# Refined attention: the two layers over the scores in eight smaller TensorE tiles, with units of twice the groups

**Profile.** One profiled execution on the slowest core, in us unless ns is written; L12 is line 12 of the kernel. 1 busy time (PEld: TensorE's weight loads), 2 busy tenths in 40 slices (PEclk: granted clock), 3 DMA queues, 4 the chain that ended last, 5 costly groups with the idle time before them and its releaser, 6 DMA issues. The chain is left out here.

```text
span 2650.6 us, 33669 instructions
## 1 busy us (share of the span) xinstructions
PE 2315.4 (87%) x11509; PEld 1110.5 (42%) x11509; DVE 1712.3 (65%) x3246; ACT 1289.2 (49%) x2028; POOL 548.7 (21%) x727
## 2 busy tenths in 40 slices
PE   6999989999949388998889898979989898896998
PEld 4433334333338343444344433534344444335443
DVE  6677757776641466775847566567857566574677
ACT  4654536554424143665735537327656547274221
POOL 0000000000043353332413223433413223141000
PEclk9999989999969699999989899989999999998999
DMA  3000000000063223222212131132212230311443
GB/s 102 19 1 1 1 0 0 0 1 0 1 176 117 67 64 102 55 56 72 56 54 73 43 92 29 40 99 67 62 52 64 55 82 20 92 33 63 97 98 80
DMA packets 134954, 144.78 MB, mean 55 GB/s; under 512 B 28624, under 2 KB 106096, under 8 KB 132336
## 3 DMA queue, kind: packets, MB, share of 16 engines
q1 hardware_dynamic: 132752, 138.59, 19.3%
q0 software_dynamic: 2048, 4.20, 0.5%
HBM read 50.85 MB, written 20.59 MB: 27 GB/s over the span
## 5 line engine op out<-in xcount | busy, mean ns | idle before, releaser
L1631 ACT ACTIVATE work<-work 128x1024 f32<-128x1024 f32 (+24 forms) x304 | 281.2, 932 | 468.6 <-DVE work L1716 467.1
L1676 POOL TENSOR_TENSOR arena<-arena,score_tab 128x512 f32<-128x512 f32 (+27 forms) x384 | 363.2, 948 | 545.4 <-PE ps L1563 545.3
L1716 DVE TENSOR_TENSOR work<-ps,hid_tab 128x512 f32<-128x512 f32 (+30 forms) x768 | 352.9, 510 | 176.5 <-PE ps L1563 173.4
L641 ACT ACTIVATE ca_p<-ca_s,exp_shift 128x1024 f32<-128x1024 f32 x256 | 271.4, 1110 | 251.2 <-PE ca_s L584 251.2
L1563 PE MATMUL ps<-arena,kron 64*128 64x512 f32 (+24 forms) x1216 | 319.2, 604 | 81.7 <-DMA arena<-xT 73.9
L1573 PE MATMUL ps<-work,kron 128*64 128x512 f32 (+24 forms) x1216 | 307.2, 584 | 51.4 <-DVE mx L1726 42.5
L1549 PE MATMUL ps<-kT,qs 128*128 128x512 f32 (+7 forms) x768 | 290.0, 504 | 12.7 <-DVE qs L1705 5.3
L653 DVE TENSOR_TENSOR ca_acc<-ca_acc,ca_p 128x1024 f32<-128x1024 f32 x192 | 233.1, 1214 | 72.1 <-ACT ca_p L641 65.1
L584 PE MATMUL ca_s<-qT,kT 64*128 64x512 f32 x1024 | 258.9, 625 | 3.9 <-PEq L67 3.6
L595 PE MATMUL ca_o<-ca_p,V 128*64 128x512 f32 x1024 | 247.5, 605 | 0.0
L1588 PEld LDWEIGHTS ps<-ident,arena 128*128 128x128 f32 x1152 | 137.8, 150 | 203.3 <-issue 151.8
(11 more groups left out here) (276 smaller groups left out, 3009.0 us busy)
## 6 DMA issues: line engine op xcount, KB each, us to landing
arena<-stage SPq DMA_DIRECT2D x80, 256.0 KB, 3.5
arena<-xT SPq DMA_DIRECT2D x80, 256.0 KB, 3.5
wb<-expert_weights SPq DMA_DIRECT2D x32, 512.0 KB, 6.3
queries<-arena SPq DMA_DIRECT2D x16, 512.0 KB, 3.5
stage<-queries SPq DMA_DIRECT2D x14, 512.0 KB, 4.3
arena<-stage SPq DMA_DIRECT2D x16, 224.0 KB, 3.1
arena<-xT SPq DMA_DIRECT2D x16, 224.0 KB, 3.1
second_weights<-second SPq DMA_DIRECT2D x1, 3472.0 KB, 15.5
```

Source lines behind the costliest of these rows:

```text
L641: nc.scalar.activation(probs[n % RING][:, :], S[n % 2][:, :], ACT.Exp, bias=room[:, a:a + 1]).then_inc(exp_made, 1)
L1631: nc.scalar.activation(h2, h2, ACT.Gelu).then_inc(gelu_made, 1)
L1676: last = nc.gpsimd.tensor_tensor(f, f, score_tab[:, start:start + w], op=ALU.add)
L1716: last = nc.vector.tensor_tensor(hs(n)[:, a * BANK + i * w:a * BANK + i * w + w], hp(m, a)[:, i * w:i * w + w], hid_tab[:, start:start + w ...
```

**Starting point.**

| what | us |
|---|---|
| TensorE busy, whole span | 2315.4 (87%) |
| VectorE busy | 1712.3 (65%) |
| ScalarE busy | 1289.2 (49%) |
| GpSimd busy | 548.7 (21%) |
| TensorE in the refined attention, beside the two layers: scores (L1549) | 290.0 |
| transposes (L1588) | 201.5 |
| product with V (L1598) | 130.8 |
| output projection (L1606) | 31.8 |

**Computes.**

```python
scores = einsum("bhid,bhjd->bhij", q, k) / sqrt(64)          # 16 heads
kerple = -softplus(log_p) * log1p(softplus(log_a) * |i - j|) # per head
combined = concat([scores over heads, kerple over heads])    # 32 numbers for each (i, j)
hdn = gelu(combined @ w1 + b1)                               # w1: 32 x 32
refined = hdn @ w2 + b2                                      # w2: 32 x 16, back to heads
weights = softmax(where(causal, scores + kerple + refined, -inf))
out = (weights @ v) @ w_o
```

**Modification.** A unit takes twice the groups (2m), in pairs (i, u). The first layer is eight matmuls of 32 rows x 64 columns: row tile r holds two queries x 16 heads, its result goes to bank r, and u chooses the upper or lower 64 PSUM partitions. The second layer is eight matmuls of 64 rows x 32 columns, u choosing the rows and one of two banks. A unit fills banks 0 to 3; an entry takes one pair of them, and the semaphore for their reading is one for each pair. The gelu is two instructions for a unit, each on half of it. LAG is 2 steps instead of 4, a unit may be followed by two entries, transposes have two banks instead of three, and the groups of a tile's softmax are cut in other sizes. The table of kerple sums has its lower half shifted by one group.

```diff
@@ first_experts: the table @@
-                last = nc.tensor.matmul(to[:, 0:hi - lo], w1k[0:64, :], hid_tab[0:64, lo:hi], start=True, stop=True)
+                later = max(lo, QR)
+                nc.tensor.matmul(to[0:64, 0:hi - lo], w1k[0:2 * H, 0:64], hid_tab[0:2 * H, lo:hi], start=True, stop=True)
+                last = nc.tensor.matmul(to[64:128, later - lo:hi - lo], w1k[0:2 * H, 0:64], hid_tab[0:2 * H, later - QR:hi - QR],
+                                        start=True, stop=True)
...
-SLOTS = 6
+SLOTS = 3
...
-    LAG = 4
+    LAG = 2
...
-        m = chunks[k][-1][2]
+        m = 2 * chunks[k][-1][2]
         return TILES[k] * P + QR * (g // m * m + m)
...
-    units = [(k, g, m, at, min(w, width(k, g) - at)) for k in range(NT) for g4 in range(0, NG, 4)
-             for at, w, m in chunks[k] for g in range(g4, g4 + 4, m)]
+    span = [max(4, 2 * chunks[k][-1][2]) for k in range(NT)]
+    units = [(k, g, m, at, min(w, width(k, g) - at)) for k in range(NT) for first in range(0, NG, span[k])
+             for at, w, m in chunks[k] for g in range(first, first + span[k], 2 * m)]
...
-    sizes = [(4, 4, 5, 3) if length[k] > 6 * P else (4, 4, 4, 4) if length[k] > BANK else (7, 6, 3) if length[k] > 2 * P else (10, 6) if length[k] > P else (NG,)
+    sizes = [(4, 4, 4, 4) if length[k] > 5 * P else (8, 8) if length[k] > BANK else (6, 6, 4) if length[k] > 2 * P else (12, 4) if length[k] > P else (NG,)
...
-    behind = [LAG + (4 if length[k] > BANK else 5 if length[k] > P else 6) for k in range(NT)]
+    behind = [LAG + (2 if length[k] > BANK else 3) for k in range(NT)]
...
-            if may_add(k):
-                add_entry()
+            for _ in range(2):
+                if may_add(k):
+                    add_entry()
...
-        rp = bank(4)
-        z = lambda t: bank(5 + t % 3)
+        rp = lambda u: bank(4 + u)
+        z = lambda t: bank(6 + t % 2)
...
@@ TensorE, hidden @@
-                for a in range(QA):
-                    half = slice(64 * a, 64 * a + 64)
-                    last = nc.tensor.matmul(hp(m, a)[:, 0:groups * w].rearrange("p (g w) -> p g w", g=groups), kron1[half, :],
-                                            F(n)[half, :, :], start=True, stop=True)
+                for r in range(QP):
+                    if r % 2 == 0 and used[m][r // 2]:
+                        pe.wait_ge(hp_read[r // 2], used[m][r // 2])
+                    pair = slice(2 * H * r, 2 * H * (r + 1))
+                    for u in range(2):
+                        last = nc.tensor.matmul(hp(r)[64 * u:64 * u + 64, 0:groups * w].rearrange("p (g w) -> p g w", g=groups),
+                                                kron1[pair, 0:64], F(n)[pair, u, :, :], start=True, stop=True)
                 last.then_inc(h_made, 1)
@@ TensorE, refine @@
-                pe.wait_ge(gelu_made, n + 1)
+                pe.wait_ge(gelu_made, 2 * n + 2)
...
-                for a in range(QA):
-                    last = nc.tensor.matmul(rp[64 * a:64 * a + 64, 0:w], kron2[:, 0:64], hs(n)[:, a * BANK:a * BANK + w],
-                                            start=True, stop=True)
+                for r in range(QP):
+                    for u in range(2):
+                        last = nc.tensor.matmul(rp(u)[2 * H * r:2 * H * (r + 1), 0:w], kron2[64 * u:64 * u + 64, 0:2 * H],
+                                                hs(n)[64 * u:64 * u + 64, r * BANK:r * BANK + w], start=True, stop=True)
@@ ScalarE, gelu @@
-                act.wait_ge(hp_read, 2 * (place[m] + 1))
-                h2 = hs(n).rearrange("p (a w) -> p a w", a=QA)[:, :, 0:w]
-                nc.scalar.activation(h2, h2, ACT.Gelu).then_inc(gelu_made, 1)
+                for x in range(2):
+                    act.wait_ge(hp_read[x], used[m][x] + 1)
+                    h2 = hs(n)[:, 2 * BANK * x:2 * BANK * (x + 1)].rearrange("p (a w) -> p a w", a=2)[:, :, 0:w]
+                    nc.scalar.activation(h2, h2, ACT.Gelu).then_inc(gelu_made, 1)
@@ VectorE, hidden @@
-                for a in range(QA):
+                for r in range(QP):
                     for i in range(groups):
-                        start = ORIGIN - (TILES[k] * P + QR * (g + i) + QR // QA * a) + at
-                        last = nc.vector.tensor_tensor(hs(n)[:, a * BANK + i * w:a * BANK + i * w + w], hp(m, a)[:, i * w:i * w + w],
+                        start = ORIGIN - (TILES[k] * P + QR * (g + 2 * i) + 2 * r) + at
+                        last = nc.vector.tensor_tensor(hs(n)[:, r * BANK + i * w:r * BANK + i * w + w], hp(r)[:, i * w:i * w + w],
                                                        hid_tab[:, start:start + w], op=ALU.add)
-                    last.then_inc(hp_read, 1)
+                    if r % 2:
+                        last.then_inc(hp_read[r // 2], 1)
```

More of the change, by code:

```diff
@@ L1058, in _ @@
             for of, lo, hi in table:
-                nc.vector.tensor_scalar(hid_tab[:, lo:hi], of[:, 0:hi - lo], b1k[:, 0:1], None, op0=ALU.add).then_inc(kerple_dve, 1)
+                nc.vector.tensor_scalar(hid_tab[:, max(lo, QR):hi], of[:, max(lo, QR) - lo:hi - lo], b1k[:, 0:1], None, op0=ALU.add).then_inc(kerple_dve, 1)
             dve.wait_ge(experts_in, 48)
@@ L1346 @@
 NG = 16
-QA, QQ = 2, 4
+QA, QQ, QP = 2, 4, 4
 ORIGIN = N
@@ L1366, in load_kerple @@
             for a in range(QA):
-                lo = 64 * a + H * q
-                sp.dma_start(kron1[lo:lo + H, cols], w1[0:H, :]).then_inc(loaded, 16)
+                r = QQ * a + q
+                sp.dma_start(kron1[H * r:H * (r + 1), HID * (r % 2):HID * (r % 2 + 1)], w1[0:H, :]).then_inc(loaded, 16)
             sp.dma_start(w1k[H * q:H * (q + 1), cols], w1[H:2 * H, :]).then_inc(loaded, 16)
-            sp.dma_start(kron2[cols, H * q:H * (q + 1)], w2).then_inc(loaded, 16)
+            sp.dma_start(kron2[cols, H * (q % 2):H * (q % 2 + 1)], w2).then_inc(loaded, 16)
             sp.dma_start(b1[cols, :], ins["L1_attn_b1"].rearrange("(m a) -> m a", a=1)).then_inc(loaded, 16)
@@ L1384, in refined_attention @@
     nc = core.nc
-    LAG = 4
-    f_in = core.signals("f_in0 f_in1")
-    (q_in, q_spread, s_made, hp_read, h_made, gelu_made, r_made, padded, kerple_added, f_made, max_step,
+    LAG = 2
+    f_in, hp_read = core.signals("f_in0 f_in1"), core.signals("hp_read0 hp_read1")
+    (q_in, q_spread, s_made, h_made, gelu_made, r_made, padded, kerple_added, f_made, max_step,
      max_made, p_made, inverted, p_normed, z_made, z_out, pv_made, oT_out, y_made, x_step, x_done) = core.signals(
-        "q_in q_spread s_made hp_read h_made gelu_made r_made padded kerple_added f_made max_step "
+        "q_in q_spread s_made h_made gelu_made r_made padded kerple_added f_made max_step "
         "max_made p_made inverted p_normed z_made z_out pv_made oT_out y_made x_step x_done")
@@ L1448, in may_add @@
         K, f = entries[entry][0:2]
-        if entry and entry == entry0[K] and len(steps) < entry_step[-1] + 7:
+        if entry and entry == entry0[K] and len(steps) < entry_step[-1] + 4:
             return False
@@ L1474, in refined_attention @@
             ends[last] = (k, lo, hi)
-            rate = 2 if hi == NG else 1
+            rate = 4 if hi == NG else 2
             held[last] = max(0, turned - last - LAG)
@@ L1481, in refined_attention @@
             lo = hi
-        blocks = [(begin + 2 + jb // 3, k, jb) for jb in range(length[k] // P)]
+        blocks = [(begin + 1 + jb // 4, k, jb) for jb in range(length[k] // P)]
         value_blocks += blocks
@@ L1489, in refined_attention @@
     spread_at = {max(entry_step[entry0[k]] - 1, entry_step[entry0[k] - 1] + 1): k for k in range(1, NT)}
-    zeroed = [(k, g) for k, g, m, at, w in units if at + w == width(k, g) for g in range(g, g + m) if width(k, g) < length[k]]
+    zeroed = [(k, g) for k, g, m, at, w in units if at + w == width(k, g) for g in range(g, g + 2 * m) if width(k, g) < length[k]]
     refined_at = {m + LAG: n for n, m in enumerate(unit_step)}
@@ L1505, in F @@
             k, g, m, at, w = units[n]
-            return rows[:, g:g + m, base[k] + at:base[k] + at + w]
+            return rows[:, g:g + 2 * m, base[k] + at:base[k] + at + w].rearrange("p (i u) w -> p u i w", u=2)
         row = lambda k, g: rows[:, g, base[k]:base[k] + width(k, g)]
-        hs = lambda n: work[:, n % SLOTS, :]
+        hs = lambda n: work[:, 2 * (n % SLOTS):2 * (n % SLOTS) + 2, :].rearrange("p x w -> p (x w)")
         oT = lambda k: rows[:, HG:HG + NP, base[k]:base[k] + P]
-        front = [m for m in range(len(steps)) if steps[m]]
-        place = {m: i for i, m in enumerate(front)}
-        hp = lambda m, a: bank(2 * (place[m] % 2) + a)
-        rp = bank(4)
-        z = lambda t: bank(5 + t % 3)
+        uses, half_of, used = [0, 0], {}, {}
+        newer = 1
+        for m, step in enumerate(steps):
+            if step and step[0] == "H":
+                used[m] = tuple(uses)
+                uses = [uses[0] + 1, uses[1] + 1]
+                newer = 1
+            elif step:
```

(36 more changed lines are left out.)

**Forecast.** TensorE was taken to set the pace. Of about 313 us leaving it, some 185 us would reach the end, with both engines near 77% busy over a stage of about 1400 us: 2465 us, range 2370 to 2610.

**Effect.** Slower: a run takes 6.9% more time than it did.

The changed kernel takes 2833.58 us (2823.43 to 2840.2) against 2649.58 us: a ratio of 1.0686, with a 95% interval of 1.0644 to 1.0728. It is slower by some 184 us.

A forecast was written before the change was run, and what follows sets the result against it.

The forecast's parts named there:

- the two layers would halve: First and second layer on TensorE, 319.2 and 307.2 us: both halve if eight tiles overlap as two do now.
- TensorE and VectorE would then be equally loaded: From 1650 to 1900 us, TensorE's 222 us of work become some 167, while VectorE's 162 stay.
- both would run some 77% busy: From 1650 to 1900 us, both engines near 77% busy: that stretch takes 216 us instead of 250, 13.5% less.
- That eight tiles run together: In both layers' matmuls, eight tiles overlap as two do now, so the same streaming serves twice the groups.
- The fear that only two tiles would overlap: Rival in both layers: float passes block the queue, both layers double, about 3100 us; chance of slower overall 0.14.
- price of 3100 us: Time if only two tiles overlap: a double unit needs 16 records at 0.26 us instead of 8.
- That 313 us leave TensorE: Both layers halve, so about 313 us leave TensorE, of which some 185 us reach the end.
- That the coarser buffers cost little: First layer fills all four banks, next unit waits half by half, two transpose banks; within the 77% busy, not priced separately.

**Why the prediction was wrong.**

It said that the two layers would halve, that TensorE and VectorE would then be equally loaded, and that both would run some 77% busy, so that the kernel would go from 2650 to 2465 us. It took 2833.58 us (ratio 1.0686, 1.0644 to 1.0728).

**The main cause.** A unit of twice the groups fills all four PSUM banks of the first layer, so no second set is left in which TensorE could work on while VectorE reads the first. What that can cost was measured from the other side: the kernel before, cut to one pair of banks for units and entries (the score matmuls, which use the same banks) and otherwise unchanged, took 2878.83 us in its one run, 228 us more, with 213 us of TensorE's time spent waiting for VectorE to read those banks. In the changed kernel TensorE waits 183.9 us for VectorE's additions, which read the first layer's banks; before it waited 7.7 us for them. Its idle time rose by 232.3 us and its busy time fell by 47.9: that is the 184 us. The Trainium skill's page "TensorEngine Tiling (Array Packing)", Restrictions and Gotchas, says that row tiling raises the pressure on PSUM, since different row tiles write to different banks; this case agrees, with four banks for a unit instead of two and the 183.9 us of wait in the trace.

**That eight tiles run together: right, where all eight may start.** The fear that only two tiles would overlap did not come true. (Its price of 3100 us did not follow from its terms either: both layers doubled would add 626 us to 2650.) Sixteen records of 512 columns in eight tiles end within 1.09 us, as four records in two tiles did in 1.08. The lines of the two kernels, with the second layer at 512 columns, before:

```profile
1075.36 1.08 PE L1573 MATMUL ps<-work,kron 128*64 128x512 f32 x4
```

and after:

```profile
1095.54 1.09 PE L1592 MATMUL ps<-work,kron 64*32 64x512 f32 x16
```

The Trainium skill's page "TensorEngine Tiling (Array Packing)", Key Properties, says that different tiles can run matmuls in parallel; with eight of them this trace agrees. But the first layer waits for its banks pair by pair, four tiles for each pair, and then the two halves run one after the other. Two units of the first layer, both at a granted clock of 1.00, show it. In the second one the weights of the last four tiles (PEld, TensorE's weight load) wait until 1693.43 for an addition, and the same 16 records take 2.22 us instead of 1.11:

```profile
1109.39 1.11 PE L1581 MATMUL ps<-arena,kron 32*64 32x512 f32 x16
...
1692.30 2.22 PE L1581 MATMUL ps<-arena,kron 32*64 32x512 f32 x16
...
1693.43 0.21 PEld L1581 LDWEIGHTS ps<-arena,kron 32*64 32x64 f32 x8 [0.92 <-DVE work L1736]
```

**That 313 us leave TensorE: about half of it did.** The two layers fell by 171.5 us, from 626.4 to 454.9. There are 2432 / 16 = 152 units, and at the 1.09 us of full clock two layers would cost some 152 x 2 x 1.09 = 331 us at most, so the tiles themselves are as good as predicted. The other 124 us (or more) went to two things. One is the first layer's wait between its halves: the 76 units of full width are busy 147.0 us in the first layer and 102.6 us in the second, where no such wait stands between the tiles.

```profile
L1581 PE MATMUL ps<-arena,kron 32*64 32x512 f32 x1216 | 147.0, 769 | 88.8 <-DVE work L1736 37.3 <-DVE xT L1716 21.9 <-issue 20.4
L1592 PE MATMUL ps<-work,kron 64*32 64x512 f32 x1216 | 102.6, 738 | 3.5 <-DVE mx L1747 2.8 <-ACT work L1651 0.4
```

The other is the granted clock. In the stretches of the two batch elements (1000 to 1460 us and from 1700 us on) it was 0.95 and 0.94 before and 0.79 and 0.81 after. With the old tiles put back into the same units and banks it was 0.91, so in this schedule it falls with the small tiles; work that the tiles do not touch, the scores, took 290.0 us before, 311.9 us with the old tiles put back and 342.6 us in the changed kernel. In one and the same schedule the small tiles took 142 us from the layers and 63 us from the time (2896.99 to 2833.58).

**That the coarser buffers cost little: the step that failed.** The prediction saw that the next unit waits for VectorE one half of its banks at a time and that the transposes lose a bank, and it then set a busy share of 77% for both engines without pricing that wait from a row. In the changed kernel the waits for the additions alone are 183.9 us, about the whole loss. From 1650 to 1900 us VectorE is busy 144.91 of 250 us, 58%, and TensorE 79% at the lower clock. The new units, banks and schedule with the old tiles cost 247 us (2896.99 us). Smaller parts of that were measured singly: the third transpose bank is worth 43 us in the kernel before; normalising two steps later gives 35 us back in the changed kernel, since VectorE then waits 12.7 instead of 93.1 us for the exponentials while the full banks stand behind it; and a second layer one step later gives 44 us more (2754.17 us). The parts overlap and do not add up to the 247. With the normalising and the second layer both later the kernel is still 104 us slower than before, with 112 us of waits for the additions.

What stays open: how the eight tiles would do with a spare set of banks. Two sets of four would be all eight banks, with none left for the second layer and the transposes; no such kernel was run, so the loss of the second set is priced in the kernel before and not in the changed one. Nor were three other parts of the 247 us measured by themselves: the new sizes of the softmax groups, the second entry after a unit, and one signal for four filled banks instead of two. Why the small tiles go with a lower clock is open too.

**What to carry to other kernels.**

Before a matmul is cut into row tiles, count the PSUM banks: here four row tiles took four banks where two had taken two, and a gain in matmul time (63 us here, at equal units, banks and schedule) can be worth less than the second buffer that it is paid with, between two engines that hand each unit to each other. When two engines become equally loaded, the buffer between them is the resource to price: take one set away in the kernel at hand and measure, which here gave 228 us at once. Then look at what stands ahead of the reading engine in its own queue, since with no bank in reserve a wait of VectorE for exponentials became a wait of TensorE. And where small tiles are to run together, see that they may all start together: here a wait between the two halves of a unit made its first layer take 2.22 us instead of 1.11.

**What the runs showed that was not expected.**

Many short waits did not bring the clock down: with one pair of banks in the kernel before TensorE was idle 497 us of the span (2877.0 - 2380.1), no wait for these banks was longer than 2.2 us, and the granted clock was still 0.931 (0.939 before). Longer ones did so only a little, with the old tiles in the new schedule: up to 6.0 us for the additions, and 0.92 over the whole span. The eight small tiles in that same schedule ran at 0.86, with waits up to 6.4 us, although TensorE was busy nearly as long (80% against 81%). A busy time at the lower clock holds less work, so the equal shares do not mean equal work, and no run separates the shape of the tiles from the work that they leave out.
